# A rebuilt output stage: one transfer for all masks, and an 18-slot ring for x1

## The diff under test

The 64 mask transfers of the output stage become one, into a tile MA that holds 16 groups by 8 rows on its partitions and four such blocks side by side, in f16 rather than bf16. The constants that spread a mask row over the channels are laid out anew, 32 rows by four places, and fetched (0.5 MB) over the convolution's weights once the last convolution is done. The first-pixel fix is one operation for all groups. TensorE writes to three PSUM buffers in turn rather than two. All 18 buffers that hold x1 at the start of the stage form one ring, so that each of the first 46 groups is followed by a fetch into its own buffer, issued ahead of its store. The loops of the stage are unrolled.

```diff
-BACK = RESIDENT
+KEPT = RESIDENT + EARLY
+BLOCKS = 16
...
+def spread_table():
+    import numpy as np
+
+    t = np.zeros((128, 4, 4, 128), np.float16)
+    for row in range(128):
+        place, chunk, image = row // 8 % 4, row % 8 // 2, row % 2
+        t[row, place, chunk, CH * image:CH * (image + 1)] = 1.0
+    return t.reshape(128, 4 * 4 * 128)
...
-        MB = sb("MB", [128, TILES, PX], bf16)
-        MK = sb("MK", [128, 4, HALF], bf16)
+        MB = sb("MB", [128, TILES, PX], f16)
+        MK = sb("MK", [128, 2, HALF], f16)
+        MA = sb("MA", [128, GROUPS // BLOCKS, HALF], f16)
...
+        spread = wst[:, 0:BLOCKS, :].rearrange("p (v c) o -> p v c o", v=4)
...
+        def x1_flat(p):
+
+            n = p % KEPT
+            if n >= RESIDENT:
+                return early_group(n - RESIDENT)
+            return X[:, TILES * n:TILES * (n + 1), :].rearrange("p k x -> p (k x)")
 
         def x1_tile(p, k):
 
-            if not is_early(p):
-                return x1_group(p)[:, k, :]
-            return early_group(p.plus - RESIDENT)[:, k * PX:(k + 1) * PX]
+            return x1_flat(p)[:, k * PX:(k + 1) * PX]
+
+        def x1_arrived(p):
+
+            return 16 * (p // KEPT + (1 if p % KEPT >= RESIDENT else 0))
...
             sp.wait_ge(s["conv_done"], 2 * NT)
+            sp.dma_start(wst[:, 0:BLOCKS, :].rearrange("p a b -> p (a b)"), spread_dram[:, :])\
+                .then_inc(spread_again_in, 16)
...
-            def fetch_masks(p):
-                if not p.exists():
-                    return
-                before = (p + -4).value(TILES, TILES)
-                wait_all((s["bc2_done"], before))
-                sp.dma_start(mask_rows(p.slot(4)), step_of(mask_dram, group_at(p))).then_inc(masks_in[p.slot(4)], 16)
+            sp.dma_start(MA[:, :, :], mask_dram.rearrange("(s q) r x -> (q r) s x", q=BLOCKS)).then_inc(masks_in, 16)
 
             def fetch_x1(p):
-                if not p.exists():
-                    return
-                again = p.i is not None or p.plus >= RESIDENT + EARLY + BACK
-                last = p + -(BACK if again else RESIDENT + EARLY)
-                wait_all((s["t_done"], last.value(TILES, TILES)))
-                sp.dma_start(x1_group(p).rearrange("p k x -> p (k x)"), step_of(x1_dram, group_at(p)))\
-                    .then_inc(back_in[(p + -(RESIDENT + EARLY)).slot(RESIDENT)], 16)
+                sp.wait_ge(s["t_done"], TILES * (p - KEPT + 1))
+                sp.dma_start(x1_flat(p), x1_dram[group_at(p)]).then_inc(back_in[p % KEPT], 16)
 
             def put(p):
-                wait_all((s["out0_ready"], p.value(1, 1)), (s["out1_ready"], p.value(1, 1)))
+                sp.wait_ge(s["out0_ready"], p + 1)
+                sp.wait_ge(s["out1_ready"], p + 1)
                 for image in range(2):
-                    sp.dma_start(images_of(out_v, group_at(p), image), results(p)[rows_of(image)])\
-                        .then_inc(out_stored[p.slot(4)], 16)
-
-            for n in range(3):
-                fetch_masks(At(None, n))
-            for n in range(RESIDENT + EARLY):
-                fetch_masks(At(None, n + 3))
-                if n < RESIDENT:
-                    fetch_x1(At(None, RESIDENT + EARLY + n))
-                put(At(None, n))
-            fetch_masks(At(None, RESIDENT + EARLY + 3))
-            put(At(None, RESIDENT + EARLY))
-            with sp.Fori(0, 2) as i:
-                for q in range(BACK):
-                    p = At(i, RESIDENT + EARLY + 1 + q, times=BACK)
-                    fetch_masks(p + 3)
-                    fetch_x1(p + (BACK - 1))
-                    put(p)
-            for n in range(RESIDENT + EARLY + 1 + 2 * BACK, GROUPS):
-                fetch_masks(At(None, n + 3))
-                fetch_x1(At(None, n + BACK - 1))
-                put(At(None, n))
+                    sp.dma_start(images_of(out_v, At(None, group_at(p)), image), results(p)[rows_of(image)])\
+                        .then_inc(out_stored[p % 4], 16)
+
+            for p in range(GROUPS):
+                if p + KEPT < GROUPS:
+                    fetch_x1(p + KEPT)
+                put(p)
...
             def spread_again(p):
+                group = group_at(p)
+                rows, place = slice(32 * (group % BLOCKS // 4), 32 * (group % BLOCKS // 4) + 32), group % 4
                 for k in range(TILES):
-                    if k == 0:
-                        wait(pe, s["first_fixed"], p.value(1, 1))
-                    wait(pe, s["gain_ready"], p.value(TILES, k - 1))
+                    n = TILES * p + k
+                    wait(pe, s["gain_ready"], n - 2)
                     for h in range(2):
-                        last = mm(conv[:, k, h * HALF:(h + 1) * HALF], spread[:, 2 * k + h, :],
-                                  MK[:, p.slot(4), :], start=True, stop=True)
+                        last = mm(conv[:, n % 3, h * HALF:(h + 1) * HALF], spread[rows, place, 2 * k + h, :],
+                                  MA[rows, group // BLOCKS, :], start=True, stop=True)
                     last.then_inc(s["bc2_done"], 1)
 
-            for n in range(4):
-                spread_again(At(None, n))
-            with pe.Fori(0, 15) as i:
-                for q in range(4):
-                    spread_again(At(i, 4 + q))
+            pe.wait_ge(spread_again_in, 16)
+            pe.wait_ge(s["first_fixed"], 1)
+            for p in range(GROUPS):
+                spread_again(p)
...
             def gain(p):
 
-                g = group_at(p)
+                g = At(None, group_at(p))
                 for k in range(TILES):
-                    wait(act, s["bc2_done"], p.value(TILES, k + 1))
-                    if k == 0:
-                        wait(act, out_stored[p.slot(4)], (p + -4).round(4, 32, 32))
-                    nc.scalar.activation(results(p)[:, k, :], conv[:, k, :], ACT.Identity,
+                    n = TILES * p + k
+                    act.wait_ge(s["bc2_done"], n + 1)
+                    if k == 0 and p >= 4:
+                        act.wait_ge(out_stored[p % 4], 32 * (p // 4))
+                    nc.scalar.activation(results(p)[:, k, :], conv[:, n % 3, :], ACT.Identity,
                                          scale=kept_of(g, k, coef_c), bias=kept_of(g, k, coef_a))\
                         .then_inc(s["gain_ready"], 1)
 
             def add_mean(p):
 
-                if not p.exists():
-                    return
-                wait(act, s["t_done"], p.value(TILES, TILES))
+                act.wait_ge(s["t_done"], TILES * (p + 1))
                 at = results(p)[:, 1, :]
-                nc.scalar.activation(at, at, ACT.Identity, bias=kept_of(group_at(p), K_MEAN + 1))\
+                nc.scalar.activation(at, at, ACT.Identity, bias=kept_of(At(None, group_at(p)), K_MEAN + 1))\
                     .then_inc(s["out1_ready"], 1)
 
-            for n in range(RESIDENT + EARLY + 1):
-                gain(At(None, n))
-                add_mean(At(None, n - 1))
-            with act.Fori(0, 3) as i:
-                for q in range(BACK):
-                    p = At(i, RESIDENT + EARLY + 1 + q, times=BACK)
-                    gain(p)
-                    add_mean(p + -1)
-            for n in range(RESIDENT + EARLY + 1 + 3 * BACK, GROUPS):
-                gain(At(None, n))
-                add_mean(At(None, n - 1))
-            add_mean(At(None, GROUPS - 1))
+            gain(0)
+            for p in range(1, GROUPS):
+                gain(p)
+                add_mean(p - 1)
+            add_mean(GROUPS - 1)
...
-            def fix_first(p):
-
-                if not p.exists():
-                    return
-                wait(dve, masks_in[p.slot(4)], p.round(4, 16, 16))
-                at, g = MK[:, p.slot(4), 0:1], group_at(p)
-                has_pad = first[:, g.plus:g.plus + 1] if g.i is None else first[:, bass.ds(g.value(1), 1)]
-                v.tensor_tensor(at, at, has_pad, ALU.max).then_inc(s["first_fixed"], 1)
+            dve.wait_ge(masks_in, 16)
+            v.tensor_tensor(MA[:, :, 0], MA[:, :, 0], fix[:, :], ALU.max).then_inc(s["first_fixed"], 1)
+            dve.wait_ge(s["pow_out"], 1)
+            then(v.tensor_scalar(end[:, 10:11], inv[:, :], -1.0, None, ALU.add))
+            v.tensor_scalar(coef_c[:, :, :], rstd, end[:, 10:11], None, ALU.mult).then_inc(s["coef_ready"], 1)
 
             def scale(p):
 
-                fix_first(p + 1)
-                g = group_at(p)
+                g = At(None, group_at(p))
                 for k in range(TILES):
-                    wait(dve, s["gain_ready"], p.value(TILES, k + 1))
-                    if k == 0:
-                        wait_x1(dve, p)
+                    dve.wait_ge(s["gain_ready"], TILES * p + k + 1)
+                    if k == 0 and x1_arrived(p):
+                        dve.wait_ge(back_in[p % KEPT], x1_arrived(p))
                     at = results(p)[:, k, :]
```

(53 more changed lines are left out.)

## What the kernel has to compute

```python
def _L1_conv_ref(x):                     # x is _gn(x1)
    x1 = x.sum(axis=1)
    m = x1 != 0                          # a mask of one value per pixel and image
    ...
    inv = 1.0 / jnp.sqrt(var + EPS)      # mean and var over all images, by the mask
    xn = x * inv[None, :, None, None]
    out = jnp.where(m[:, None, :, :], xn, x)
    has_pad = (pad > 0)[:, None]         # images with fewer masked pixels than the fullest
    out = out.at[:, :, 0, 0].set(jnp.where(has_pad, x00 * inv[None, :], out[:, :, 0, 0]))
    return out

x = x + _L0_conv_ref(_gn(x), L0_conv_conv_w, L0_conv_conv_b, L0_conv_h0)
x = x + _L1_conv_ref(_gn(x))
```

## The kernel as it stood

| | before |
|---|---|
| median of 3 runs | 2009.5 us (2007.85 to 2011.24) |
| profiled execution: its own time | 2002.98 us |
| its span in the profile | 2001.2 us |
| busy, PE / DVE / ACT / POOL | 1735.0 / 1549.3 / 1210.8 / 868.9 us |
| HBM read / written | 191.69 / 122.16 MB |
| fetches of x1 in the page's list of issues | 46 of 1024 KB, median 9.5 us to landing |

### Its profile

The page is one execution under the profiler, slowest core; times in us unless marked ns, Lnnn a source line. Parts: engine busy times, 40 slices in busy tenths (PEclk is TensorE's granted clock), DMA queues, the critical chain, the costliest instruction groups (busy, mean ns, idle before and its releaser), DMA issues.

```text
span 2001.2 us, 66822 instructions
## 1 busy us (share of the span) xinstructions
PE 1735.0 (87%) x28602; PEld 859.1 (43%) x28602; DVE 1549.3 (77%) x2552; ACT 1210.8 (61%) x1220; POOL 868.9 (43%) x538
## 2 busy tenths in 40 slices
PE   3999999999999999999999999999999973333333
PEld 2555555555555555555555555555555541000000
DVE  3688888888888888888888888888888775666666
ACT  2566666666666666666666666666666645666666
POOL 4455555555555555555555555555555540000000
PEclk9999999999999999999999999999999995555555
DMA  7244544444544444444444444445333135999999
GB/s 175 85 125 124 133 127 119 137 124 128 133 125 128 129 125 131 129 123 132 128 125 131 130 123 122 132 128 126 87 85 86 37 107 195 394 274 416 420 423 248
DMA packets 100596, 317.72 MB, mean 159 GB/s; under 512 B 11584, under 2 KB 45376, under 8 KB 87040
## 3 DMA queue, kind: packets, MB, share of 16 engines
q1 hardware_dynamic: 100352, 313.90, 53.2%
HBM read 191.69 MB, written 122.16 MB: 157 GB/s over the span
## 4 chain that ended last, share of the span: by engine, by line
PE 82%; DMA 11%; SPq 3%; DVE 2%; issue 1%; ACT 1%; POOL 0%; DVEq 0%; ACTq 0%; POOLq 0%
PE conv L477 76%; DMA MK<-mask_dram 10%; PE sums L501 3%; PE conv L555 1%; SPq L430 1%; PE stat L490 1%; DMA XA<-in_x 1%; SPq L416 1%; SPq L424 0%; DVE Y L969 0%; DMA MB<-mask_dram 0%; DVE S L969 0%; DVE MK L958 0%; ACT Y L673 0%; SPq L326 0%
## 5 line engine op out<-in xcount | busy, mean ns | idle before, releaser
L477 PE MATMUL conv<-XH,wst 64*64 64x496 f16 (+3 forms) x18432 | 1058.8, 378 | 2.5 <-DVE wst L899 2.5
L477 PEld LDWEIGHTS conv<-XH,wst 64*64 64x64 f16 x18432 | 531.7, 107 | 508.8 <-issue 53.6
L715 POOL TENSOR_TENSOR X<-X,H 128x1024 f32<-128x1024 f32 x128 | 360.7, 2818 | 609.9 <-DVE H L826 609.9
L477 PE MATMUL conv<-XL,wst 64*64 64x496 f16 (+3 forms) x9216 | 546.5, 378 | 0.3 <-issue 0.3
L477 PEld LDWEIGHTS conv<-XL,wst 64*64 64x64 f16 x9216 | 263.7, 107 | 222.9 <-issue 2.5
L590 ACT ACTIVATE F<-conv,both 128x1024 f32<-128x1024 f32 x128 | 154.3, 1205 | 313.7 <-PE conv L477 313.7
L600 ACT ACTIVATE S<-conv,both 128x1024 f32<-128x1024 f32 x128 | 154.3, 1205 | 312.1 <-PE conv L477 307.5
L555 PE MATMUL conv<-MK,spread 128*128 128x512 bf16 x256 | 120.8, 626 | 195.6 <-DVE MK L958 195.0
L842 DVE SCALAR_TENSOR_TENSOR Y<-MB,Y 128x1024 f32<-128x1024 bf16 x128 | 285.7, 2266 | 1.7 <-DMA MB<-mask_dram 1.7
L706 POOL TENSOR_TENSOR XL<-XN,XH 128x1024 f16<-128x1024 f32 x128 | 261.2, 2064 | 14.9 <-ACT XH L582 14.9
L722 POOL TENSOR_TENSOR pw<-ve,power 128x4 f32<-128x4 f32 x67 | 131.2, 1959 | 155.2 <-DVE ve L810 155.2
(11 more groups left out here) (110 smaller groups left out, 1247.0 us busy)
## 6 DMA issues: line engine op xcount, KB each, us to landing
X<-in_x SPq DMA_DIRECT2D x128, 512.0 KB, 6.6
x_dram<-X SPq DMA_DIRECT2D x52, 1024.0 KB, 5.9
X<-x_dram SPq DMA_DIRECT2D x46, 1024.0 KB, 9.5
XA<-in_x SPq DMA_DIRECT2D x128, 256.0 KB, 7.4
MB<-mask_dram SPq DMA_DIRECT2D x128, 256.0 KB, 4.1
out_dram<-Y SPq DMA_DIRECT2D x64, 512.0 KB, 7.2
out_dram<-F SPq DMA_DIRECT2D x32, 512.0 KB, 7.3
out_dram<-S SPq DMA_DIRECT2D x32, 512.0 KB, 7.3
```

The source lines that it names most:

```text
L477: last = mm(square(to)[:, top:bottom, left:right], wst[rows_of(from_half), TAPS * wpart + tap, outs], source.rearrange("p (a b) -> p a b", ...
L715: nc.gpsimd.tensor_tensor(at, at, pixels(H, h), ALU.add).then_inc(s["x1_ready"], 1)
```

## Measured

New time over old: 0.9835, so faster.

The kernel after takes 1974.93 us (median, 1974.56 to 1975.46) beside 2008.67 us for the kernel before; the ratio is 0.9835, with a 95% interval of 0.9816 to 0.9854. The profiled execution has a span of 1973.0 us, against 2001.2 us before. The profiled execution of the kernel before was faster than its median, so the two traces account for 28.2 of the 33.7 us between the medians.

What follows compares the result with a forecast made beforehand. After the last convolution, transfers were taken to bind the kernel. The 3 to 4 us loose at the start and between stretches, plus half of 7 us from store-only groups, made about 7 us less: 2002.5 us, range 1984 to 2012 us.

Steps and rivals of the forecast that it cites:

- The way it would move: Whole kernel: faster by over 0.2% at chance 0.62, within 0.2% at 0.27, slower by over 0.2% at 0.11.
- The stretch with fetches: Output stage while x1 is fetched: a group fetched and stored moves 2.10 MB, 5.0 us at 418 GB/s, for 45 steps.
- The failed step: Last 18 groups, only stored: 4.8 us each at 218 to 221 GB/s; share may rise from 0.91 to 1, giving 4.4 us.
- backlog: Output stage: mask waits (7.90 us for one, 29.61 us for six) mostly stand behind megabytes of x1 and output, and this stays.
- The term that was to lose 3.5 us: Store-only groups: 4.8 us becoming 4.4 us would save 7 us in all, of which half was counted.
- The rival on the fast side: Store-only groups are held by masks, not rate; they fall to 3.6 us, 21 us less, about 1986 us; no separate chance given.
- loose at the start and between stretches: Output stage: stores issued over 315 us against 311 us by rate, so 3 to 4 us could be won.
- The way to a slower time: Last groups' masks: the 0.5 MB table fetched ahead delays their chain by 2.4 us, giving 2014 us; slower had chance 0.11.

## Review

### Why the prediction was wrong

The measured gain is 33.7 us by the medians (2008.67 to 1974.93 us, ratio 0.9835 with an interval of 0.9816 to 0.9854); 2002.5 us was forecast, 7 us of gain, with a range down to 1984 us. The way it would move was right, the size was not.

**The main cause.** In the kernel before SyncE issued a mask transfer of 8 KB between the stores of every two groups. Where no fetch of x1 ran, these transfers in SyncE's queue held the stage: 1.97 us of issue for the mask and 2.7 us for the two store halves, back to back, 4.8 us per group. The change takes the masks out of that queue, and the last groups follow each other in 3.28 us, at ScalarE's pace. With all masks in one transfer, and only what that needs changed, the kernel before took 1977.93 us. With 64 transfers that no compute engine waits for put back on SyncE's queue, the kernel after took 1994.77 us. With the same transfers issued by GpSimd it took 1975.57 us.

**The stretch with fetches: right.** It was said that bytes bind there, 5.0 us per group (one fetched and one stored) at 418 GB/s, and that this would stay. The kernel after takes 224.4 us for 45 steps, 4.99 us each, at 423 GB/s.

**The failed step: the store-only groups.** For the groups that are only stored, the prediction took 218 to 221 GB/s at a DMA share of 0.91 as near the limit of the transfers, allowed 4.4 us per group at best, and read the waits on masks as backlog that would stay. All three failed. With the masks out of SyncE's queue the stores ran at 304 to 326 GB/s and a group took 3.28 us. The transfers were slow there, as it read, but not at the best they could do: a 4 KB packet of a transfer took 313 ns at the median in the kernel before and 162 ns in the kernel after. Nor was there a deeper backlog to read: in the kernel before the stores landed in 5.8 us there, against 8.1 us while fetches ran. The term that was to lose 3.5 us (18 groups of 4.8 us) lost 19.9 us, by the issue times of the two traces. A mask's issue of 1.97 us on SyncE stood in the chain of the kernel before that the prediction drew on; the prediction quoted the waits on the masks beside it, and gave no price for SyncE's own time.

**The rival on the fast side: right in size, half right in cause.** The prediction named as a rival that masks, and not the rate, held the store-only groups, which would fall to 3.6 us, 21 us less. They fell to 3.28 us, and 19.9 us were won there. But all it told of how masks hold a group were the waits of the chain on a mask's transfer. Waiting was the smaller part: with the unused transfers on SyncE's queue, letting TensorE wait for them raised the time from 1994.77 to 1998.64 us; and the kernel before with its masks on GpSimd's queue, all its waits kept, took 1983.84 us.

**The start and the steps with fetches.** The prediction counted 3 to 4 us as loose at the start and between stretches. 8.3 us were won outside the store-only groups: 6.0 us over the 45 steps with fetches and 2.3 us before the first store. The way to a slower time, a chain delayed by the new 0.5 MB table of constants, did not come: the first store was issued at 1677.8 us, not later than before (1680.1).

The Trainium skill, page "DMA: Bandwidth & Descriptors", section "Issuing engines are not separate DMA queues", says that issuing from several engines saves only the sequencer's issue time, which is usually small beside the transfer. The runs differ on the size: a mask's issue took 1.9 us of a cycle of 4.77 us, and moving the issues to GpSimd took 19 us off the kernel (1994.77 to 1975.57 us). The same page's section "Rules for kernel authors" advises coalescing many small transfers into a large one; the run with one mask transfer in place of 64 agrees in its time, with a ratio of 0.9846, though the same 64 small transfers cost nothing on GpSimd's queue.

**What stays open.** Why SyncE takes 1.9 us for an issue when only stores surround it and 0.64 us when fetches do was not settled; the runs show that neither the shape of the transfer (16 rows in place of 8: 1993.93 us) nor an engine's wait for its data makes it. The packets were slow in the same stretches, 313 ns in the kernel before and 305 ns with the unused transfers on SyncE's queue (1930 to 1960 us), and 162 ns with them on GpSimd's (1930 to 1955 us). No run tells whether long issues make the transfers slow or slow transfers hold the issues up; that the masks' place in this queue brings both is shown. Putting the transfers back returned about 20 of the 34 us, and 24 with TensorE's wait; the other 10 us were not traced to one cause by a run. What the ring of 18, the third PSUM buffer and the unrolled loops are worth lies within the intervals of the runs.

### What to carry to other kernels

Before a stretch below the best transfer rate of the same kernel is called transfer-bound, lay the issues of its queue end to end. If they leave no gap, the queue of the issuing engine may be what holds it, and a small transfer can cost it much: here 1.97 us for 8 KB beside 2.7 us for 1 MB in two stores. A high busy share of the DMA engines does not rule this out (0.91 here), and a shorter time to landing than in the faster stretch speaks for it (5.8 against 8.1 us). Gapless issues alone do not prove it, as the issues may be held up by the transfers; the cheap test is to move the small transfers to an idle engine's queue.

### What the runs showed of the hardware that was not expected

- The length of an issue on SyncE differed with what surrounded it. With the unused transfers on SyncE's queue an 8 KB mask took 0.64 us among fetches and stores, and 1.9 to 2.0 us among stores alone, though more bytes were under way in the first case (423 against 223 GB/s).
- Stores in halves of 64 partitions reached 326 GB/s when nothing else was issued on SyncE, and 329 GB/s with the unused transfers on GpSimd's queue; a DMA share of 0.91 at 218 to 224 GB/s had looked like a limit. The share stayed high because each packet took longer: 313 ns at the median for 4 KB, against 162.
- The first store came 2.3 us earlier, by the traces in part because small GpSimd operations of the last normalisation were shorter. In the kernel before two of them ran beside a VectorE operation on full tiles:

```profile
1652.48 1.23 DVE L842 SCALAR_TENSOR_TENSOR Y<-MB,Y 128x1024 f32<-128x1024 bf16 x1 [0.60 <-DMA MB<-mask_dram]
1653.05 0.72 POOL L726 TENSOR_TENSOR norm<-pw,scales 128x4 f32<-128x4 f32 x1
...
1653.72 1.19 POOL L728 TENSOR_TENSOR norm<-pw,scales 128x4 f32<-128x4 f32 x1
```

In the kernel after that operation started later, behind a mask that landed later, and the same two took 0.20 us each:

```profile
1652.51 0.20 POOL L700 TENSOR_TENSOR norm<-pw,scales 128x4 f32<-128x4 f32 x1
1652.67 0.20 POOL L702 TENSOR_TENSOR norm<-pw,scales 128x4 f32<-128x4 f32 x1
...
1653.08 1.23 DVE L816 SCALAR_TENSOR_TENSOR Y<-MB,Y 128x1024 f32<-128x1024 f16 x1 [1.74 <-DMA MB<-mask_dram]
```

No run was made to test this one.
